# Moving one subtraction from VectorE to GpSimd and reordering the products that read it

## The edit

In the loop the low halves of kT are subtracted on GpSimd, between its work on base and its first inverse deviation; VectorE keeps these subtractions for the last two matrices. Each block of scores takes the products in the order high by high, low x1T by high kT, high x1T by low kT. TensorE waits for the high halves at the start of a matrix, and for each slice's low half only ahead of the first product that reads it. VectorE waits for the low halves of the matrix before, ahead of writing kT again.

```diff
--- before.py
+++ after.py
@@ -411,16 +411,17 @@
                 for c in blocks:
                     if c == 0:
                         pe.wait_ge(kT_hi_ready, DB * b + DB)
-                        pe.wait_ge(kT_lo_ready, DB * b + DB)
                     if b < LAST - 1:
                         pe.wait_ge(rT_lo_ready, HB * (b + 1) + c + 1)
                     if b == LAST - 1 and c < 2:
                         pe.wait_ge(v_ready, 2 * b + c + 1)
-                    for s, t in ((x1T_hi, kT_hi), (x1T_hi, kT_lo), (x1T_lo, kT_hi)):
+                    for s, t in ((x1T_hi, kT_hi), (x1T_lo, kT_hi), (x1T_hi, kT_lo)):
                         for d in range(DB):
+                            if c == 0 and t is kT_lo:
+                                pe.wait_ge(kT_lo_ready, DB * b + d + 1)
                             last = pe.matmul(bank[S_banks(b)[c]][:, :], s[:, d, cols(c)], t[:, d, :],
                                              start=(d == 0 and s is x1T_hi and t is kT_hi),
-                                             stop=(d == DB - 1 and s is x1T_lo))
+                                             stop=(d == DB - 1 and t is kT_lo))
                     last.then_inc(S_filled, 1)
 
             def make_y1(b, c):
@@ -895,6 +896,8 @@
             def make_kT(b, a):
                 dve.wait_ge(maskrow_in[b % 2], in_count(b))
                 dve.wait_ge(kT_filled, DB * b + a + 1)
+                if b >= 1:
+                    dve.wait_ge(kT_lo_ready, DB * b)
                 dve.tensor_tensor(kT[:, a, :], bank[kT_bank[a]][:, :], maskrow[b % 2][:, :], ALU.mult).then_inc(kT_ready, 1)
 
             def kT_low(b, a):
@@ -1124,11 +1127,9 @@
                 make_kT(i - 1, 0)
                 if first:
                     rT_low(i, 2)
-                kT_low(i - 1, 0)
                 make_kT(i - 1, 1)
                 if first:
                     rT_low(i, 3)
-                kT_low(i - 1, 1)
                 if prepare:
                     two_degrees(i + 1, (1,))
                 if first:
@@ -1247,6 +1248,11 @@
                                    b2_row[:, :].rearrange("p (a d) -> p a d", a=1).to_broadcast([P, NB, D]),
                                    ALU.add).then_inc(base_ready, 1)
 
+            def kT_low(b, a):
+                pool.wait_ge(kT_hi_ready, DB * b + a + 1)
+                pool.tensor_tensor(kT_lo[:, a, :], kT[:, a, :], kT_hi[:, a, :].bitcast(F32),
+                                   ALU.subtract).then_inc(kT_lo_ready, 1)
+
             def y1_low(b, h):
                 pool.wait_ge(y1_hi_ready, 2 * b + h + 1)
                 pool.tensor_tensor(gy_lo[:, h, :], y1[:, h, :], gy_hi[:, h, :].bitcast(F32),
@@ -1267,6 +1273,10 @@
                     inverse_std(1, i - 1)
                 if first:
                     make_base(i)
+                if tail:
+                    kT_low(i - 1, 0)
+                    kT_low(i - 1, 1)
+                if first:
                     inverse_std(0, i)
                     y1_low(i, 0)
                     y1_low(i, 1)
```

## The computation

```python
qk = X @ Wqk                        # X: 512 x 256, the first layer's result (x1 in the kernel)
q, k = jnp.split(qk, 2, axis=-1)
v = X @ Wv
k_m = k * mask[:, :, None]
agg = jnp.einsum('bij,bjd->bid', adj, k_m)
w = inv_scale * mask * jnp.einsum('bid,bid->bi', q, agg)
L = jax.nn.softmax(w, axis=1)[:, :, None] * v
x = _layernorm(X + L)
```

## Where the time went without the edit

| what | before |
|---|---|
| time, median of 3 runs | 688.63 us (688.51 to 688.98) |
| the profiled execution's own time | 688.68 us |
| span of the profiled execution | 686.7 us |
| TensorE products busy | 661.0 us (96%) |
| VectorE busy | 582.0 us (85%) |
| ScalarE busy | 350.5 us (51%) |
| GpSimd busy | 205.9 us (30%) |
| mean granted TensorE clock | 0.991 |
| span from 50 to 650 us: TensorE, VectorE, GpSimd busy | 596.86, 519.40, 190.09 us of 600 |

### One profiled run, no edit

The page is one execution under the profiler, slowest core; times in us unless marked ns, Lnnn a source line. Parts: engine busy times, 40 slices in busy tenths (PEclk is TensorE's granted clock), DMA queues, the critical chain, the costliest instruction groups (busy, mean ns, idle before and its releaser), DMA issues.

```text
span 686.7 us, 11895 instructions
## 1 busy us (share of the span) xinstructions
PE 661.0 (96%) x4382; PEld 597.3 (87%) x4382; DVE 582.0 (85%) x1561; ACT 350.5 (51%) x683; POOL 205.9 (30%) x183
## 2 busy tenths in 40 slices
PE   8989999999999999999999999999999999999992
PEld 7778998989899898988989898898989889898871
DVE  5978889888898888889898888989888988888586
ACT  5554546455554744555474454547455464645321
POOL 0234133242513324241332424133242323323201
PEclk9999999999999999999999999999999999999997
DMA  8743331232333124232321423232142313100001
GB/s 292 140 114 49 106 78 47 86 99 64 77 107 79 47 62 113 74 77 85 79 68 62 109 78 77 65 101 68 63 100 86 76 48 103 37 1 32 1 1 61
DMA packets 75770, 53.43 MB, mean 78 GB/s; under 512 B 45248, under 2 KB 62528, under 8 KB 75712
## 3 DMA queue, kind: packets, MB, share of 16 engines
q1 hardware_dynamic: 75712, 52.66, 28.5%
HBM read 36.34 MB, written 8.39 MB: 65 GB/s over the span
## 4 chain that ended last, share of the span: by engine, by line
PE 86%; DVE 4%; ACT 2%; POOL 1%; issue 1%; POOLq 0%; ACTq 0%
PE bank L315 17%; PE bank L421 12%; PE bank L432 12%; PE bank L359 11%; PE bank L343 9%; PE bank L334 8%; PE bank L404 6%; PE bank L393 6%; PE bank L376 4%; PE bank L369 2%; POOL gy L1252 1%; DVE stats L843 1%; DVE x1T_lo L887 0%; DVE wide L892 0%; ACT HT L593 0%
## 5 line engine op out<-in xcount | busy, mean ns | idle before, releaser
L432 PE MATMUL bank<-W2T_hi,wide 128*128 128x256 f32 x512 | 93.4, 281 | 0.0
L616 ACT ACTIVATE r<-z 128x512 f32<-128x512 f32 x64 | 40.4, 631 | 100.0 <-DVE z L839 99.7
L1233 POOL TENSOR_TENSOR varp<-moments,eps_col 128x4 f32<-128x4 f32 x48 | 10.1, 210 | 270.2 <-DVE moments L852 270.2
L359 PE MATMUL bank<-W1T_hi,gy 128*128 128x512 f32 x256 | 83.3, 396 | 1.5 <-ACT gy L626 1.5
L432 PEld LDWEIGHTS bank<-W2T_hi,wide 128*128 128x128 f32 x512 | 79.8, 190 | 0.9 <-issue 0.2
L827 DVE SCALAR_TENSOR_TENSOR wide<-bank,Be,wide 128x256 fp32r<-128x256 f32 x128 | 54.0, 475 | 26.2 <-ACT wide L608 26.2
L608 ACT ACTIVATE wide<-bank,Be 128x256 fp32r<-128x256 f32 x128 | 53.8, 471 | 43.0 <-PE bank L315 41.2
L1252 POOL TENSOR_TENSOR gy<-y,gy 128x512 fp32r<-128x512 f32 x32 | 42.0, 1315 | 106.9 <-ACT gy L652 106.9
L432 PE MATMUL bank<-W2T_lo,wide 128*128 128x256 f32 x256 | 71.9, 281 | 0.0
L315 PE MATMUL bank<-gy,H 128*128 128x256 f32 x512 | 64.0, 284 | 3.0 <-POOL gy L1252 3.0
L315 PEld LDWEIGHTS bank<-gy,H 128*128 128x128 f32 x512 | 62.4, 192 | 3.4 <-issue 3.4
(11 more groups left out here) (139 smaller groups left out, 1610.4 us busy)
## 6 DMA issues: line engine op xcount, KB each, us to landing
adj_raw<-in_adj_dram SPq DMA_DIRECT2D x15, 1024.0 KB, 5.6
x_raw<-in_x_dram SPq DMA_DIRECT2D x16, 512.0 KB, 3.9
out_dram<-result SPq DMA_DIRECT2D x15, 512.0 KB, 3.2
row<-in_adj_dram SPq DMA_DIRECT2D x16, 256.0 KB, 4.2
maskrow<-in_nodemask_dram SPq DMA_DIRECT2D x16, 256.0 KB, 3.3
adj_raw<-in_adj_dram SPq DMA_DIRECT2D x4, 256.0 KB, 4.4
y<-in_L_gnn_W_dram SPq DMA_DIRECT2D x1, 512.0 KB, 8.5
v<-in_L_gnn_W_dram SPq DMA_DIRECT2D x1, 512.0 KB, 11.1
```

The costliest lines, as they stand in the source:

```text
L359: last = pe.matmul(bank[z_bank[c]][:, :], g[:, d, cols(c)], w[:, d, :], start=(d == 0 and g is gy_hi and w is W1T_hi), stop=(d == DB - 1 a ...
L432: last = pe.matmul(bank[y1_banks(b)[c // 2]][:, cols(c % 2, D)], s[:, k, cols(c)], w[:, k, :], start=(k == 0 and s is rT_hi and w is W2T_h ...
```

## Expected

TensorE was taken to bound the kernel (busy 661.0 of 686.7 us). 14 x 0.35 = 4.9 us plus about 0.2 us gave 688.6 - 5.1 = 683.5 us; allowing for returning gaps, 683.8 us, range 682.0 to 687.2.

## Timing with the edit

The kernel now needs 0.92% less time.

The changed kernel takes 682.18 us (median of 6 runs, 681.3 to 683.69). The kernel before takes 688.81 us beside it (median of 6, 687.41 to 689.16). The ratio is 0.9908, with a 95% interval from 0.9893 to 0.9924: 6.6 us, or 0.9%, faster. The profiled execution took 683.16 us.

The account below looks back on a forecast made before the run.

Parts of the forecast that it names:

- The reading of the gap as a wait for data: Ahead of a matrix's first score block, TensorE's 0.35 us idle is a wait for kT_lo; 15 times, 5.0 us in all.
- The other candidate: Ahead of the scores, 0.35 us is TensorE's own wait cost: gap stays, 2.8 us added, about 691.4 us; slower 0.04.
- The deadline for GpSimd: In a loop turn, GpSimd's low halves end at about 354.15 and 355.50, needed from about 356.1 us; about 0.5 us spare.
- The earlier second masking: On VectorE in a loop turn, the second masking can start up to 0.6 us earlier once the subtractions leave.
- The two subtractions: The low halves of kT in a loop turn: a GpSimd subtraction of this size takes 1.29 us.
- the first reader's weights: In the first score block, low-half products load weights after four products of 0.23 us, 0.92 us after about 355.20.
- a little off for gaps that might come back elsewhere: Allowance outside the closed gap: the forecast went from the summed 683.5 us to 683.8 us.
- The loop: Ahead of the scores in 14 loop turns, 0.35 us saved each: 4.9 us less.
- The last matrix: Outside the loop, low halves stay on VectorE but are needed later: about 0.2 us less.

## Looking back

### Why the prediction was right

**The main cause.** TensorE no longer stops ahead of the scores, because it asks for the low halves only when a product reads them. That is worth 0.38 us in each of 14 loop turns (40.45 to 40.07 us) and about 0.5 us at the last matrix. The waits alone, moved into the first block of scores with the order of the products, VectorE and GpSimd left as they were, gave a ratio of 0.9913 (682.36 us, 95% interval 0.9893 to 0.9933) to the kernel before, beside 0.9923 for the whole change. Both of these were built on the kernel before with a plain copy in place of the transposing DMA for the adjacency pattern, which by itself changed nothing (688.6 us, ratio 1.0006).

**The reading of the gap as a wait for data.** The prediction took 0.35 us of idle time, which the trace put down to "issue", for a wait for the second low half, because the scores' weights came 0.07 us behind that half's end. This held. With the subtractions moved to GpSimd and TensorE's waits left at the start of the block, the halves ended later, the gap grew to 0.69 us and again ended 0.07 us behind them, and the kernel took 693.5 us, ratio 1.0078. The other candidate, that the gap was TensorE's own cost of taking up its waits, would have left the gap as it was there, and open in the kernel with the waits moved. One row of the trace before names the releaser outright, at the last matrix, where the second low half ends at 666.96 us:

```profile
667.08 0.30 PEld L421 LDWEIGHTS bank<-kT_hi,x1T_hi 128*128 128x128 f32 x2 [0.43 <-issue]
667.11 0.70 PE L421 MATMUL bank<-kT_hi,x1T_hi 128*128 128x512 f32 x2 [0.27 <-DVE kT_lo L902]
```

There the weight load's row still says "issue" and only the product's row says kT_lo. The Trainium skill, Perfetto Trace Analysis, Optimization Strategy, advises to take the gaps of the most contended engine and to find the semaphore and the instruction behind each; in the loop turns here that meant to match end times by hand, since their rows name none.

**The deadline for GpSimd.** The prediction had the low halves on GpSimd end at 355.50 in a turn where they were needed from about 356.1 on, 0.5 us to spare. The earlier second masking, "up to 0.6 us" in the prediction, came true: it started 1.32 us behind the first, where it had been 1.98 us, 0.66 us sooner. The spare time was less: in the changed kernel's turn they end at 353.55, and the first product that reads a low half loads its weights at 353.70; the second half itself is needed by the product after it, 0.23 us later, so about 0.4 us were left. The two subtractions took 1.30 and 1.67 us, where the prediction had 1.29 each, and the first reader's weights were loaded 0.80 us behind the scores' first ones, where it had 0.92. No stop came of it.

**The size.** The prediction summed 5.1 us, and then took a little off for gaps that might come back elsewhere: none did. So it forecast 683.8 us where 682.18 was measured, and the gain was mis-sized on the small side. The loop gave 5.4 us where 4.9 had been summed. The idle time shown on the weight load, 0.35 us, is not the whole price of a stop: the scores also became 0.11 us shorter a turn, while stage v gave 0.26 us; of the 0.11 us, 0.09 lie between the first pair of products and the second (0.54 us before, 0.45 after). The last matrix gave 0.51 us (0.41 in stage v, 0.10 in the scores), where 0.2 us had been put. Together that is 5.9 us. The measured medians are 6.6 us apart, because of the kernel before 5 of 6 runs took 688.5 us or more, as those with the drop of the clock near the start do, and of the changed kernel 3 of 6. Sorted so by their times, the slower runs are 5.7 us apart (means of 683.2 against 688.9) and the quicker ones 6.0 us (a mean of 681.4 against the one run of 687.4). What the medians show beyond that, up to 6.6 us, is chance.

**What the move to GpSimd did.** It was not needed, and gave nothing. With the new order and the moved waits on TensorE alone, and the subtractions left on VectorE (582.0 us busy, as before), the kernel took 681.41 us, ratio 0.9907 (0.989 to 0.9923); with the whole change, built the same way, 682.4 us, ratio 0.9923 (0.9898 to 0.9948). In both, all turns from the second on take 40.07 us, but for one of 40.00. VectorE's busy time fell by 14.5 us, and the time didn't see it: ahead of the scores TensorE had stopped for the low halves alone, and once they are asked for later VectorE delivers them in time as well. The move comes first in the description of the change, and it is the part that by itself costs 0.8%. The order of the products by itself is worth nothing either (687.46 us, ratio 0.9995, not told from 1): together with the moved waits it puts the deadline off by two more products, 0.46 us. GpSimd's slower subtractions use that time: they end 0.65 us behind the scores' first weight load, while in the old order the second half is asked for about 0.56 us behind it (an estimate from the kernel with the waits alone, where the first load is at 352.73 us and the two that need low halves run from 353.07 to 353.48, 0.19 us each). VectorE's don't need it. GpSimd's subtractions with the moved waits in the old order were not tried.

### What to carry to other kernels

On the engine that bounds the kernel, put each wait ahead of the first instruction that reads the data, piece by piece, before moving work to other engines; here two waits, moved by two and three products of 0.23 us, were worth the whole 0.9%. A slower engine may take over work without loss only if its end still falls before the new deadline, so compute the deadline first; with the old one the same move cost 0.8%. Idle time called "issue" ahead of an instruction with several waits should be matched by hand against the ends of what it waits for, in more than one turn.

### What the runs showed of the hardware

**The clock.** In some executions of both kernels TensorE's granted clock drops to half for some 3 us near the start, behind an idle stretch of 2.2 us. From busy times by stretch, the changed kernel (the stretch and its length in us; busy us and number of operations of PE, PEld, VectorE, ScalarE and GpSimd; granted clock, DMA share, GB/s):

```profile
44.00:46.00 2.00, 0.28 (x2) 0.31 (x3) 2.00 (x3) 0.36 (x1) 1.57 (x1) 1.00 0.16 62
46.00:48.00 2.00, 2.00 (x14) 2.00 (x13) 1.90 (x9) 0.00 (x0) 0.00 (x0) 0.68 0.00 0
48.00:50.00 2.00, 2.00 (x12) 2.00 (x11) 1.35 (x5) 1.29 (x3) 0.00 (x0) 0.50 0.02 4
```

The same stretches of the kernel that has only the new order and the moved waits on TensorE, where the clock did not fall:

```profile
44.00:46.00 2.00, 0.86 (x7) 0.89 (x8) 2.00 (x3) 0.00 (x0) 0.99 (x1) 1.00 0.00 1
46.00:48.00 2.00, 2.00 (x19) 2.00 (x18) 1.90 (x9) 0.71 (x2) 0.00 (x0) 1.00 0.00 0
48.00:50.00 2.00, 2.00 (x15) 1.82 (x14) 1.13 (x3) 1.92 (x4) 0.00 (x0) 1.00 0.02 4
```

A granted clock of 0.50 is the level of 1.2 GHz, and 1.00 that of 2.4 GHz. In both executions TensorE had been idle for 2.2 us, until 45.7 us in the one and 45.1 us in the other, waiting for GpSimd's low half of y1, and then took up a run of products at full clock; in the one the clock then fell, in the other not. The first stage of the loop takes 5.37 us with the drop and 3.81 to 3.85 us without, so it costs 1.5 us. Over whole executions of the changed kernel, the three with a mean granted clock of 0.990 took 682.79 to 683.69 us, and the three with 0.992 or 0.993 took 681.3 to 681.57 us. Differences under 2 us between medians of few runs of this kernel say little.

**GpSimd's subtraction.** The same 128x512 subtraction took 0.69 us on VectorE and 1485 ns in the mean on GpSimd, 2.15 times as long. The Trainium skill, GPSIMD Engine Reference, 3.1 Elementwise, has GpSimd take 1.96 times as long as VectorE for an addition of fp32 operands with 2048 elements; the 2.15 times measured here agrees roughly. From the operations on kT_lo in the changed kernel (duration ns min/median/max, first and last start us):

```profile
L1253 POOL TENSOR_TENSOR kT_lo<-kT,kT_hi x28: 1301/1469/1676, 70.1 to 592.3; 128x512 fp32r<-128x512 f32 x28
```

In each turn the first takes 1.30 us and the second 1.67 us (in the very first turn 1.63). Why the second is slower was not tried. VectorE pays a little as well. Its scaling of an adjacency block (y from adj_raw and row, 128x512), which in the changed kernel runs beside the subtractions, took 0.75 us at the longest there, and 0.72 us in the kernel with the subtractions on GpSimd and TensorE's waits as before. In the three kernels with the subtractions on VectorE and either the waits, the order or both changed, and in the kernel before, none of its 28 took over 0.70 us.

**A pace that shifts.** Where the stop is gone, stage v takes 2.82 us in most turns and 2.74 us in a few, for the same 24 products; a turn with 2.74 us is 40.00 us long and the others 40.07. This is so with the subtractions on VectorE too (13 turns at 2.82 or 2.83 and one at 2.74 with the new order and the moved waits, and six of 14 at 2.73 or 2.74 with the waits alone), so it is not GpSimd's doing. It stays open.
